# Two-stream transformer block on eight cores: where three query transposes, their copies, and one memset stand in the order of the last attention layer

## The chip, the cores and the metric

The kernel runs on the 8 cores of one Trainium2 chip. Each core takes 4 of the 32 batches and runs the same program on its own data; nothing is exchanged between the cores. The metric is the device time in microseconds (us) of the slowest core.

## The reference, cut to what matters

Two layers follow each other. Layer 0 is a transformer block with self attention (20 heads of 64), cross attention to a context of width 256, and a gated feed-forward part. Layer 1 is the attention that this case is about: 20 heads of width 8, whose keys and values come from the context in two segments, text (tokens 0 to 76) and the rest (77 to 127), each with a softmax of its own; the two outputs are added.

```python
x = layer0(x, ctx)                       # self attention, cross attention, gated feed-forward
text, ip = ctx[:, :77, :], ctx[:, 77:, :]
q = split_heads(x @ Wq.T, 20)            # width 160 = 20 heads x 8
k, v = split_heads(text @ Wk.T, 20), split_heads(text @ Wv.T, 20)
out = merge_heads(attend(q, k, v, 1 / sqrt(8)))
k, v = split_heads(ip @ Wk_ip.T, 20), split_heads(ip @ Wv_ip.T, 20)
out = out + merge_heads(attend(q, k, v, 1 / sqrt(8)))
return out @ Wo.T + bo + x               # x is [32, 128, 160], everything in float32
```

## The kernel before

Every engine has a program written out by hand, with semaphores between them; the order on each engine is the order of the code. TensorE (PE in the profile) runs the matrix products and transposes, VectorE (DVE) maxima, subtractions and sums, ScalarE (ACT) exponentials and most copies out of PSUM, GpSimd (POOL) the elementwise work that nobody else has time for.

The last stage is layer 1. The 4 batches times 5 groups of four heads make 20 windows (W1). Two windows make a round (ROUNDS = 10), and the loop over r on each engine is a pipeline over rounds: in pass r, TensorE makes the scores of round r (`window_scores`, into pS or pAB by turns), transposes the exponentials of round r - 2 (`window_transposes`, line 1111, into the banks pT_ and pY0) and multiplies round r - 3 with the values (`window_values`, into pO). VectorE takes the maxima of the scores (`window_maxima`, line 1430) and subtracts them (`shift`, line 1440); ScalarE takes the exponential (`window_exps`, line 689) and copies the transposed result to SBUF (`turned_copies`, line 684).

The queries of the 20 windows are made in six groups, QGROUPS = 0-3, 4-7, 8-9, 10-11, 12-15, 16-19. A group is transposed by TensorE (`query_transposes(j)`, line 1084) into a PSUM bank, qT_at[j], and copied to SBUF by ScalarE (`query_copy(j)`, line 651). Groups 3, 4 and 5 use the same bank, pY1, so that the transposes of group 4 wait for the copy of group 3, and those of group 5 for the copy of group 4. Before the change these three pairs stand in passes 3, 4 and 5. Group 3's transposes wait for `query_lows` (line 1422) of all four batches on VectorE. The scores of window w wait for the copy of the group that holds w.

Two other things hang on that order. After the fifth window ScalarE copies the finished sums out of pO (`attended_copy(0)`, line 696, pass 5), and the values of window 5, which start a new batch in pO, wait for it. `spread_sums(0)` (TensorE, pass 6) writes into pY1 as well, and so waits for all six query copies.

The keys of layer 1 are split into two parts by GpSimd (`key_halves(b)`, lines 442 and 445) once the last product of layer 0's second attention has been made (o_full) and ScalarE has copied the keys of batch b out of PSUM (`kv_copy(b)`, lines 551 and 552). TensorE transposes the splits (`key_transposes`, line 934). GpSimd also clears the tile vz (line 471), in which `value_parts` later puts the values, and computes the reciprocal roots of the next normalisation (`root`, lines 380 and 382).

SBUF is reused under old names, which is why the profile shows strange ones in layer 1: the query groups are read from strB, V and staging and copied to c_all; the exponentials stand in prob; the transposed exponentials of even rounds in pT, those of odd rounds in oT and V; the masked values in vz; the masked keys in k_hi, k_lo, v_hi, v_lo, q_hi and q_lo. The page's name pY stands for both pY0 and pY1.

Of the kernel before, what the change touches and what calls it, by code (L numbers as in the profile page):

```python
# [65 lines left out]
ROUNDS = W1 // 2  # L66
# [66 lines left out]
def build(nc, x_d, ctx_d, weights_d, rests_d, wo1, wo2, w2, b1_cols, rows, l1_kv, l1_wq, l1_wo, ident_d, mask_d, spread_d, out_d):  # L133
    es = ExitStack()
    with es:
        def sb(name, shape, dt=F32):
            return es.enter_context(nc.sbuf_tensor(name, shape, dt))

        def sem(name):
            return es.enter_context(nc.semaphore(name))  # L140
# [45 lines left out]
        vz = sb("vz", [P, B * CTX + CTX])  # L186
# [68 lines left out]
        def yout(b):  # L255
# [26 lines left out]
        s1_full, mx1_done, sub1_done, e1_done, t1_full, t1_done, av1_full, r1_done, r1_full, o_copied, o1_done, vx_zero = (  # L282
            sem(n) for n in ("s1_full", "mx1_done", "sub1_done", "e1_done", "t1_full", "t1_done", "av1_full", "r1_done",
                             "r1_full", "o_copied", "o1_done", "vx_zero"))
# [74 lines left out]
        def _(pool):  # L359
# [16 lines left out]
            def root(k):  # L376

                n, b0, b1 = PARTS[k]
                pool.wait_ge(mv_ready, B * n + b1)
                pool.tensor_tensor(rstd[:, 0, b0:b1], mv[:, b0:b1, 1], eps_t[:, b0:b1], ALU.add).then_inc(var_eps, 1)  # L380
                pool.wait_ge(var_eps, k + 1)
                pool.tensor_tensor(rstd[:, 1, b0:b1], rstd[:, 0, b0:b1], minus_half[:, b0:b1], ALU.pow).then_inc(rstd_ready, 1)
# [49 lines left out]
            def key_halves(b):  # L432

                if b % 2 == 0:
                    pool.wait_ge(a_done, A_AT["kv", b] + 1)
                else:
                    pool.wait_ge(b_done, B_AT["kv", b] + 1)
                if b >= K_STACKS:
                    pool.wait_ge(kT_full, (Q1 * (b - K_STACKS + 1) - 1) // QGROUP + 1)
                k = kv_raw[b][:, 0:C].rearrange("p (g d) -> p g d", g=Q1).unsqueeze(2).broadcast_to([P, Q1, 2, 32])  # L440
                stack = k_stack[b % K_STACKS]
                pool.tensor_tensor(stack[:, :, 0:4:2, :].bitcast(F32R), k,
                                   zero.unsqueeze(2).unsqueeze(3).broadcast_to([P, Q1, 2, 32]), ALU.add).then_inc(khi_done, 1)
                pool.wait_ge(khi_done, b + 1)
                pool.tensor_tensor(stack[:, :, 1:4:2, :], k, stack[:, :, 0:4:2, :], ALU.subtract).then_inc(k_split, 1)
# [22 lines left out]
                                   head_mask.unsqueeze(2).broadcast_to([P, QH, N]), ALU.mult).then_inc(kbd_done, 1)  # L468

            pool.wait_ge(o_full, UNITS)  # L470
            pool.memset(vz[:, :], 0.0).then_inc(vx_zero, 1)
            for b in range(K_STACKS):
                key_halves(b)
            for k in range(2, 4):
                root(k)
            for b in range(K_STACKS, B):
# [25 lines left out]
        def _(act):  # L502
# [135 lines left out]
            def input_copies(i):  # L638

                act.wait_ge(xT_full, i + 1)  # L640
                t = slice(i * HT, (i + 1) * HT)
                nc.scalar.activation(xT[:, t], x_banks[i][:, 0:HT], ACT.Copy)
                nc.scalar.activation(xTr[:, t], x_banks[i][0:CR, HT:T], ACT.Copy).then_inc(xT_done, 1)
# [42 lines left out]
            def window_exps(r):  # L686
                act.wait_ge(sub1_done, r + 1)
                both = prob1[:, 2 * (r % 2):2 * (r % 2) + 2, :, :]
                nc.scalar.activation(both, both, ACT.Exp).then_inc(e1_done, 1)  # L689

            def attended_copy(b):
                act.wait_ge(av1_full, Q1 * (b + 1))
                if b >= 1:
                    act.wait_ge(o1_done, b)
                if b < B - 1:
                    nc.scalar.activation(v_flat[:, o_at:r_at], pO[:, :], ACT.Copy).then_inc(o_copied, 1)
                else:
                    act.wait_ge(r1_done, B)
                    nc.scalar.activation(o_raw, o1, ACT.Copy).then_inc(o_copied, 1)

            def spread_copy(b):
                act.wait_ge(r1_full, b + 1)
                nc.scalar.activation(r1_raw, r1, ACT.Copy).then_inc(r1_copied, 1)
# [3 lines left out]
            for r in range(ROUNDS + LAG1_V):  # L707
                if r == 1:
                    input_copies(1)
                if r in (5, 8, 10):  # L710
                    attended_copy((5, 8, 10).index(r))
                if 0 <= r - LAG1_T < ROUNDS:
                    turned_copies(r - LAG1_T)
                if r == 2:
                    for b in range(2, B):
                        query_high(b)
                if r in (6, 9, 11):
                    spread_copy((6, 9, 11).index(r))
                if 3 <= r < 6:
                    query_copy(r)  # L720
                if r < ROUNDS:
                    window_exps(r)
            attended_copy(B - 1)

        @block.tensor
        def _(pe):
            def mm(out, l, r, start, stop):
                return nc.tensor.matmul(out, l, r, start=start, stop=stop, skip_group_check=True)  # L728
# [348 lines left out]
            def query_transposes(j):  # L1077
                w0, w1 = QGROUPS[j]
                pe.wait_ge(q_split, (w1 - 1) // Q1 + 1 if j < 3 else B)
                if j in (1, 4, 5):  # L1080
                    pe.wait_ge(qT1_done, j)
                for w in range(w0, w1):
                    b, g = divmod(w, Q1)
                    last = nc.tensor.transpose(qT_at[j][:, (w - w0) * N:(w - w0 + 1) * N],
                                               q_stack[b][:, g, :, :].rearrange("p s d -> p (s d)"), ident[:, :])
                last.then_inc(qT_full, 1)
# [27 lines left out]
            def window_values(w):  # L1114
                b, g = divmod(w, Q1)
                k, first = divmod(g, GROUP_W)
                pe.wait_ge(t1_done, w + 1)
                pe.wait_ge(v1_done, b + 1)
                if g == 0 and b >= 1:
                    pe.wait_ge(o_copied, b)  # L1120
                for h in range(QH):
                    z = (g * QH + h) * 32
                    mm(o1[32 * h:32 * h + 32, k * N:(k + 1) * N], vx[b % 2][:, z:z + 32],
                       pT_pairs[w // 2 % 2][w % 2][:, h * N:(h + 1) * N], g == 0, first == GROUP_W - 1)
                for h in range(QH):
                    last = mm(sums1[32 * h:32 * h + 32, :], sum_cols[:, g * 32:g * 32 + 32],
                              pT_pairs[w // 2 % 2][w % 2][:, h * N:(h + 1) * N], False, g == Q1 - 1)
                last.then_inc(av1_full, 1)
# [15 lines left out]
            def y1_product(b):  # L1144
                if b == 0:
                    pe.wait_ge(wo3_in, 16)
                if b < B - 1:
                    pe.wait_ge(o1_done, b + 1)
                else:
                    pe.wait_ge(x3_done, b)  # L1150
                for k in range(OGROUPS):
                    if b == B - 1:
                        pe.wait_ge(last_done, k + 1)
                    last = mm(y1, oT1[:, b % 2, k, :], wo3[:, k, :], k == 0, k == OGROUPS - 1)
                last.then_inc(y1_full, 1)
# [27 lines left out]
            for r in range(1, ROUNDS + LAG1_V):  # L1183
                if r == 2:
                    input_transposes(1)
                if r < ROUNDS:
                    for i in range(2):
                        window_scores(2 * r + i)
                if r - LAG1_V in SPLIT_ROUNDS:
                    window_values(2 * (r - LAG1_V))  # L1190
                if 0 <= r - LAG1_T < ROUNDS:
                    window_transposes(r - LAG1_T)
                if r == 2:
                    for b in range(2, B):
                        queries(b)
                if 3 <= r < 6:
                    query_transposes(r)
                if r in (6, 9, 11):
                    spread_sums((6, 9, 11).index(r))
                if r in (7, 10):  # L1200
                    y1_product((7, 10).index(r))
                if 0 <= r - LAG1_V < ROUNDS:
                    for i in range(r - LAG1_V in SPLIT_ROUNDS, 2):
                        window_values(2 * (r - LAG1_V) + i)
            y1_product(B - 2)
            spread_sums(B - 1)
            y1_product(B - 1)
# [349 lines left out]
```

## Time and profile before

| what | value |
|---|---|
| median of the runs shown | 237.47 us |
| lowest of the runs shown | 236.87 us |
| the profiled execution's own time | 236.65 us |
| its span on the slowest core (core 7) | 234.9 us |
| spans of the other cores | 232.0 to 234.6 us |
| busy share of the span: PE, DVE, ACT, POOL | 96%, 59%, 62%, 57% |
| granted TensorE clock in the last stage | 1.00 of full speed |

The span runs from the first to the last instruction of a core; the time of the execution has another 1.75 us around it. A busy share is an average over very different stages. In the last 40 us all four engines take turns, so the views that matter are the timelines of the single engines in that stretch, with the idle time before each row and what ended it, and the chain of work that ended last. The ends of TensorE's rows are modelled and overlap the next row's start; the chain gives the step from one start to the next.

### The profile page before, as it was taken

How to read it: one execution, taken by the hardware profiler on the slowest of the kernel's cores; microseconds unless marked ns; L12 is line 12 of the kernel's file. 1: busy time of each engine (PE TensorE's matmuls, PEld its weight loads, DVE VectorE, ACT ScalarE, POOL GpSimd, SP SyncE). 2: the span in 40 equal slices, each digit the busy share in tenths (PEclk: the TensorE clock that was granted, in tenths of full speed). 3: DMA queues.
4: the chain of work that ended last, by engine and by line, in shares of the span. 5: the costliest groups of instructions: out<-in, count | busy, mean ns of one | idle time of the engine just before them, and what ended most of it. 6: DMA issues, size and time to landing. Idle time of an engine off the chain costs nothing.

```text
span 234.9 us, 5411 instructions; the slowest of 8 cores (232.0 to 234.9 us)
## 1 busy us (share of the span) xinstructions
PE 225.6 (96%) x1990; PEld 191.8 (82%) x1990; DVE 138.2 (59%) x299; ACT 145.6 (62%) x485; POOL 133.2 (57%) x148
## 2 busy tenths in 40 slices
PE   6799999999999999999999999999999999899995
PEld 4477898889899988788889989888879997678894
DVE  2817776574657567455547356363483349988913
ACT  2438788694969523578927457393354448897760
POOL 0285599548798864016962905142725999952220
PEclk9999999999999999999999999999999999999999
DMA  5879948701806003000010000000000000000000
GB/s 115 196 173 256 242 128 234 241 7 36 255 21 188 3 0 126 0 3 1 4 42 3 0 3 0 0 4 0 20 0 1 3 0 0 3 0 3 17 18 29
DMA packets 11004, 13.94 MB, mean 59 GB/s; under 512 B 993, under 2 KB 7778, under 8 KB 10978
## 3 DMA queue, kind: packets, MB, share of 16 engines
q1 hardware_dynamic: 10832, 13.53, 21.2%
q8 instruction: 16, 0.26, 0.4%
q10 hardware_dynamic: 146, 0.07, 0.1%
q14 instruction: 10, 0.08, 0.1%
HBM read 13.27 MB, written 0.33 MB: 58 GB/s over the span
## 4 chain that ended last, share of the span: by engine, by line
PE 81%; DVE 6%; POOL 5%; ACT 3%; DMA 2%; issue 1%; SPq 0%; POOLq 0%; DVEq 0%; ACTq 0%
PE pAB L728 23%; PE pS L728 16%; PE pY L728 13%; PE pO L728 10%; PE pT_ L728 7%; PE pO L858 3%; PE pT_ L858 3%; PE pT_ L1111 2%; DMA xc<-in_x 2%; PE pY L1111 1%; POOL q_rest L372 1%; POOL prob L399 1%; POOL q_lo L372 1%; ACT prob L540 1%; DVE nmx L1282 1%
## 5 line engine op out<-in xcount | busy, mean ns | idle before, releaser
L399 POOL TENSOR_TENSOR prob<-prob,rden 128x512 f32<-128x512 f32 x40 | 41.0, 1040 | 50.6 <-DVE rden L1290 50.2
L540 ACT ACTIVATE prob<-pAB,nmx 128x128 f32<-128x128 f32 x80 | 28.1, 379 | 6.5 <-DVE nmx L1282 6.5
L540 ACT ACTIVATE prob<-pS,nmx 128x128 f32<-128x128 f32 x80 | 28.5, 426 | 0.0
L540 ACT ACTIVATION_READ_ACCUMULATOR prob<-pS,nmx 128x1 f32 x80 | 21.4, 267 | 0.0
L1282 DVE TENSOR_REDUCE nmx<-pAB 128x4 f32<-128x512 f32 x20 | 12.9, 685 | 9.6 <-PE pAB L728 9.6
L540 ACT ACTIVATION_READ_ACCUMULATOR prob<-pAB,nmx 128x1 f32 x80 | 17.5, 218 | 0.0
L1277 DVE COPY kT<-pAB 128x512 f32<-128x512 f32 x10 | 6.9, 692 | 15.9 <-PE pAB L728 15.9
L531 ACT ACTIVATE pT<-pO 128x512 f32<-128x512 f32 x10 | 6.0, 604 | 13.6 <-PE pO L858 13.6
L689 ACT ACTIVATE prob<-prob 128x1024 f32<-128x1024 f32 x10 | 10.6, 1062 | 5.6 <-DVE prob L1440 5.6
L1277 DVE COPY kT<-pS 128x512 f32<-128x512 f32 x9 | 6.2, 690 | 12.8 <-PE pS L728 12.6
L531 ACT ACTIVATE vz<-pO 128x512 f32<-128x512 f32 x10 | 6.0, 598 | 11.9 <-PE pO L858 11.9
L1282 DVE TENSOR_REDUCE nmx<-pS 128x4 f32<-128x512 f32 x20 | 13.3, 672 | 0.0
L372 POOL TENSOR_TENSOR q_lo<-staging,q_hi 128x640 fp32r<-128x640 f32 (+2 forms) x7 | 9.5, 1357 | 4.8 <-ACT q_hi L505 4.7
L858 PE MATMUL pO<-ident,prob 128*128 128x128 f32 x80 | 12.1, 273 | 0.2 <-POOL prob L399 0.2
L858 PE MATMUL pT_<-ident,prob 128*128 128x128 f32 x80 | 12.1, 273 | 0.0
L728 PE MATMUL pAB<-n_hi,q_hi 128*128 128x256 f32 (+1 forms) x30 | 11.6, 386 | 0.3 <-ACT q_hi L505 0.2
L1301 DVE COPY oT<-pT_ 128x512 f32<-128x512 f32 x10 | 6.9, 692 | 8.4 <-PE pT_ L728 8.4
L728 PE MATMUL pAB<-kT,qT 64*128 64x128 f32 x160 | 11.6, 284 | 0.2 <-ACT qT L526 0.2
L728 PEld LDWEIGHTS pAB<-kT,qT 64*128 64x128 f32 x160 | 9.7, 187 | 2.4 <-issue 1.4
L728 PE MATMUL pY<-strB,oT 128*128 128x160 f32 x72 | 11.7, 305 | 0.0
L728 PE MATMUL pY<-strA,oT 128*128 128x160 f32 x72 | 11.6, 304 | 0.0
L728 PE MATMUL pT_<-pT,V 128*64 128x128 f32 x160 | 10.9, 279 | 0.3 <-DVE vz L1295 0.3
(303 smaller groups left out, 690.9 us busy)
## 6 DMA issues: line engine op xcount, KB each, us to landing
staging<-in_k SPq DMA_DIRECT2D x5, 320.0 KB, 4.3
staging<-in_v SPq DMA_DIRECT2D x4, 320.0 KB, 3.4
staging<-in_q SPq DMA_DIRECT2D x3, 320.0 KB, 5.7
strA<-in_wo SPq DMA_DIRECT2D x1, 800.0 KB, 8.2
strB<-in_wo SPq DMA_DIRECT2D x1, 800.0 KB, 7.3
staging<-in_q_rest SPq DMA_DIRECT2D x3, 240.0 KB, 5.6
row<-in_rows SPq DMA_DIRECT2D x1, 640.0 KB, 9.5
staging<-in_w SPq DMA_DIRECT2D x2, 320.0 KB, 2.9
```

What stands on the lines that cost most here:

```text
L372: pool.tensor_tensor(lo, values, hi, ALU.subtract).then_inc(lo_done[i % SLOTS], 1)
L399: pool.tensor_tensor(v, v, rden[:, u % 2, hh, :].unsqueeze(2).broadcast_to([P, B, N]), ALU.mult).then_inc(norm_done, 1)
L531: nc.scalar.activation(pT_of[p % 2][1], pX[1][:, :], ACT.Copy).then_inc(turned[1], 1)
L540: last = nc.scalar.activation(prob[:, u % 2, hh, b * N:(b + 1) * N], duo[u % 2][hh][:, b * N:(b + 1) * N], ACT.Exp, bias=nmx[:, u % 2, hh, ...
L689: nc.scalar.activation(both, both, ACT.Exp).then_inc(e1_done, 1)
L728: return nc.tensor.matmul(out, l, r, start=start, stop=stop, skip_group_check=True)
L858: last = nc.tensor.transpose(pX[hh][:, b * N:(b + 1) * N], prob[:, u % 2, hh, b * N:(b + 1) * N], ident[:, :])
L1111: last = nc.tensor.transpose(pT1[i][:, h * N:(h + 1) * N], prob1[:, w % 4, h, :], ident[:, :])
L1277: nc.vector.tensor_copy(kT[:, p % 2, :], bank[:, :]).then_inc(ka_done, 1)
L1282: nc.vector.tensor_reduce(nmx[:, u % 2, hh, :], duo[u % 2][hh][:, :].rearrange("p (b n) -> p b n", b=B), AX.X, ALU.max, negate=True).then_ ...
L1301: nc.vector.tensor_copy(oT_of[p], pX[p % 2][:, :]).then_inc(o_done, 1)
```

## The change

Three moves, all of them in the order of the code. On TensorE, in passes 3, 4 and 5, `query_transposes(r)` goes from between the transposes and the values of the pass to behind the values. On ScalarE, in the same passes, `query_copy(r)` goes from ahead of `window_exps(r)` to behind it. On GpSimd, the memset of vz goes from ahead of the first two `key_halves` to behind them. No instruction is added or removed.

```diff
             pool.wait_ge(o_full, UNITS)
-            pool.memset(vz[:, :], 0.0).then_inc(vx_zero, 1)
             for b in range(K_STACKS):
                 key_halves(b)
+            pool.memset(vz[:, :], 0.0).then_inc(vx_zero, 1)
...
                 if r in (6, 9, 11):
                     spread_copy((6, 9, 11).index(r))
+                if r < ROUNDS:
+                    window_exps(r)
                 if 3 <= r < 6:
                     query_copy(r)
-                if r < ROUNDS:
-                    window_exps(r)
...
-                if 3 <= r < 6:
-                    query_transposes(r)
                 if r in (6, 9, 11):
                     spread_sums((6, 9, 11).index(r))
...
                 if 0 <= r - LAG1_V < ROUNDS:
                     for i in range(r - LAG1_V in SPLIT_ROUNDS, 2):
                         window_values(2 * (r - LAG1_V) + i)
+                if 3 <= r < 6:
+                    query_transposes(r)
```

TensorE, passes 3 and 4, as a difference between the orders before and after. L1111 are the transposes of the exponentials, the pO rows the values, L1084 the query transposes of group 3 (two from V) and group 4 (three from V and one from staging), the pS row the scores of windows 8 and 9.

```order
+L728 MATMUL pO<-pT,vz 32x128 x4
+L728 MATMUL pO<-pT,mask 32x128 x4
+L728 MATMUL pO<-pT,vz 32x128 x4
+L728 MATMUL pO<-pT,mask 32x128 x4
 L1084 MATMUL pY<-ident,V 128x128 x2
-L728 MATMUL pO<-pT,vz 32x128 x4
-L728 MATMUL pO<-pT,mask 32x128 x4
-L728 MATMUL pO<-pT,vz 32x128 x4
-L728 MATMUL pO<-pT,mask 32x128 x4
 L728 MATMUL pS<-q_hi,c_all 128x512 x2
```

The values of windows 0 and 1 now come first, and group 3's transposes stand directly ahead of the scores of windows 8 and 9. In pass 4 the same happens to group 4 and the values of windows 2 and 3.

ScalarE, passes 3 to 5, as a difference. L684 copies transposed exponentials, L651 is the query copy of groups 3, 4 and 5, L689 the exponential, L696 the copy of the finished sums.

```order
+L689 ACTIVATE prob<-prob 128x1024
 L651 ACTIVATE c_all<-pY 128x256
-L689 ACTIVATE prob<-prob 128x1024
 L684 ACTIVATE pT<-pT_ 128x512
 L684 ACTIVATE pT<-pY 128x512
+L689 ACTIVATE prob<-prob 128x1024
 L651 ACTIVATE c_all<-pY 128x512
-L689 ACTIVATE prob<-prob 128x1024
 L696 ACTIVATE V<-pO 128x512
```

Each of the three exponentials now stands ahead of the query copy of its pass; the copy of group 4 stands directly ahead of the copy of the finished sums.

## Rows read from the trace of the kernel before

**Rows 1.** Page, part 4: the chain that ended last, shares by engine.
```profile
PE 81%; DVE 6%; POOL 5%; ACT 3%; DMA 2%; issue 1%; SPq 0%; POOLq 0%; DVEq 0%; ACTq 0%
```
**Rows 2.** Timeline of PE, core 7: start us, us, instruction, [idle before, releaser].
```profile
172.51 0.60 PE L934 MATMUL pS<-ident,qT 128*128 128x128 f32 x4
...
201.03 0.60 PE L1111 MATMUL pY<-ident,prob 128*128 128x128 f32 x4
202.44 0.44 PE L1084 MATMUL pY<-ident,V 128*128 128x128 f32 x2 [0.81 <-DVE staging L1422]
```
**Rows 3.** Chain in order of time, 202 to 212 us: start us, us, what.
```profile
202.88 1.01 PE pO L728 x32
203.89 0.66 PE pS L728 x2
...
204.99 0.44 PE pY L1111 x4
...
206.87 0.66 PE pAB L728 x2
...
208.11 0.59 PE pT_ L1111 x4
...
209.13 0.44 PE pY L1084 x4
209.57 0.57 PE pO L728 x16
210.14 0.66 PE pS L728 x2
...
211.68 0.67 PE pY L728 x6
```
**Rows 4.** Timeline of ACT, core 7, columns as in the timeline of PE.
```profile
165.99 0.30 ACT L552 ACTIVATE kT<-pAB 128x160 f32<-128x160 f32 x1
...
200.23 0.59 ACT L684 ACTIVATE pT<-pY 128x512 f32<-128x512 f32 x1
...
202.76 0.63 ACT L684 ACTIVATE V<-pY 128x512 f32<-128x512 f32 x1
203.24 0.42 ACT L651 ACTIVATE c_all<-pY 128x256 fp32r<-128x256 f32 x1
204.81 1.06 ACT L689 ACTIVATE prob<-prob 128x1024 f32<-128x1024 f32 x1 [1.15 <-DVE prob L1440]
...
206.73 0.60 ACT L651 ACTIVATE c_all<-pY 128x512 fp32r<-128x512 f32 x1
207.21 1.07 ACT L689 ACTIVATE prob<-prob 128x1024 f32<-128x1024 f32 x1
208.17 0.60 ACT L696 ACTIVATE V<-pO 128x512 f32<-128x512 f32 x1
```
**Rows 5.** Timeline of DVE, core 7: the subtractions of rounds 4 and 5.
```profile
205.89 1.27 DVE L1440 TENSOR_TENSOR prob<-pS,nmx 128x616 f32<-128x616 f32 x2
...
209.17 1.29 DVE L1440 TENSOR_TENSOR prob<-pAB,den 128x616 f32<-128x616 f32 x2 [0.31 <-PE pY L1111]
```
**Rows 6.** Timeline of POOL, core 7: memset, last key split, first root.
```profile
164.55 1.16 POOL L471 MEMSET vz<- 128x1280 f32 x1 [4.37 <-PE pO L728]
...
168.09 0.86 POOL L445 TENSOR_TENSOR kT<-kT 128x320 f32<-128x320 f32 x1
169.81 0.26 POOL L380 TENSOR_TENSOR rstd<-mv,eps_t 128x2 f32<-128x2 f32 x1 [0.85 <-DVE mv L1230]
```
**Rows 7.** Windows, core 7: stretch, length, busy PE PEld DVE ACT POOL, clock, DMA.
```profile
201.00:203.00 2.00, 1.19 (x16) 0.78 (x18) 1.64 (x4) 2.00 (x5) 2.00 (x3) 1.00 0.00 0
203.00:207.00 4.00, 4.00 (x79) 3.29 (x72) 4.00 (x8) 2.85 (x6) 4.00 (x5) 1.00 0.01 4
```
**Rows 8.** Windows, core 6, near the start of the program.
```profile
9.00:10.00 1.00, 0.74 (x2) 0.45 (x3) 0.97 (x2) 1.00 (x4) 0.18 (x1) 1.00 0.86 216
10.00:13.00 3.00, 3.00 (x8) 2.32 (x8) 0.36 (x1) 1.97 (x4) 2.63 (x4) 0.51 0.98 214
```

## Prediction, made before the result was known

> **What bounds the kernel now.** I read the chain that ended last first, because a busy share says nothing about one stage. TensorE carries 81% of it [rows 1], so what counts is where TensorE stands still and who let it go. In the last stage the timeline of TensorE shows one such place: a pass's transposes begin at 201.03 and are all issued 0.44 later (the step that four transposes take, row 204.99 of the chain), at 201.47; the next instruction starts at 202.44 and had waited for VectorE [rows 2, 3]. That instruction is the transpose of query group 3, whose input VectorE finishes only then. So 0.97 us of issue time is lost (the timeline says 0.81, since it counts from the modelled end). From 202.44 the chain steps from one TensorE row to the next, and row 211.68 still starts where the one before ends [rows 3]: what TensorE loses or gains there is carried to the end, as long as nobody else becomes late.
>
> Then I looked at the engines around it. VectorE is busy 4.00 of 4.00 us between 203 and 207 [rows 7]: it sets its own pace there, and TensorE running ahead does not make it faster. ScalarE has a hole: after group 3's copy at 203.24 it waits 1.15 us for VectorE's subtraction before the exponential of round 3 at 204.81 [rows 4].
>
> **The memset on GpSimd: nothing.** It takes 1.16 us [rows 6]. Moved, it lets the first split start at 164.55 instead of 165.7. But the reader of that split, TensorE's key transposes, starts at 172.51 without waiting [rows 2], while the last of the two splits ends at 168.95 already now (168.09 + 0.86) [rows 6]. Nothing is gained. Can it lose? The second split needs ScalarE's copy, which ends at 166.29 [rows 4], 0.1 later than the first split would end; so the same three pieces end near 169.1. Queued behind them is the first root, which waits for VectorE until 169.81 [rows 6]. The cover is 0.7 us; without it up to 1.16 us would reach the normalisation. I take 0.
>
> **Query transposes behind the values: minus 0.97.** At 201.47 TensorE now finds the values of windows 0 and 1. They read ScalarE's copies of round 0, the last of which ends at 200.82 (200.23 + 0.59) [rows 4]. They take 1.01 [rows 3], to 202.48, and by then VectorE has let group 3 go (202.44). The wait is covered whole. Group 3's two transposes take 0.22 (half of the four in row 204.99) to 0.44 (this row, behind its wait); I take 0.3. The scores of windows 8 and 9 then start at 202.8 instead of 203.89: TensorE is 1.1 ahead. Scores 0.66, transposes of round 2 0.88 (twice 0.44), to 204.3; their bank is freed by a copy that ends at 203.39 (202.76 + 0.63) [rows 4], in time. Values of round 1: 1.01, to 205.3.
>
> **Query copies behind the exponentials: what becomes late next.** Three waits, each found by asking who reads the copy.
>
> First, group 4's transposes use the bank that group 3's copy empties. That copy was done at 203.66. Now it stands behind the exponential of round 3, which cannot start before 204.81 since VectorE is full. Exponentials hold ScalarE for 0.96 (207.21 to 208.17); so the copy runs from 205.77, takes 0.42, and ends at 206.19 [rows 4]. TensorE has been ready since 205.3: it waits 0.9 us, starts at about 206.23, needs 0.44, and reaches the scores of windows 10 and 11 at 206.67. Before, it reached them at 206.87 [rows 3]. Of 1.1 us 0.2 is left. The new wait is almost the old one, three us later.
>
> Second, the values of window 5 need the copy of the finished sums. ScalarE reached that at 208.17, behind the exponential of round 4. Now group 4's copy lies between them; its step is 0.48 (206.73 to 207.21), so the sums are copied at 208.65 and ready at 209.25 [rows 4]. The exponential before it stays at 207.21: VectorE's subtraction of round 4 starts at 205.89 and takes 1.27 [rows 5] in any case. TensorE: scores 0.66, values of window 4 0.57 (as row 209.57), transposes of round 3 0.59 + 0.44, from 206.67 to 208.93 [rows 3]. It used to fill the time with group 5's transposes (0.44 at 209.13); those stand behind the values now. So it waits 0.36, to 209.29, then 0.57 and 0.44: the scores of windows 12 and 13 come at 210.30, not 210.14. TensorE is 0.16 behind.
>
> Third, the spread of the sums in pass 6 needs all query copies. Group 5's is now behind the exponential of round 5. VectorE's subtraction of round 5 waits for TensorE's transposes [rows 5], now at 208.93 + 0.04; with 1.29 it ends at 210.26, the exponential goes from 210.30, the copy from 211.26, to 211.86 (0.60). TensorE arrives at 211.68 + 0.16 = 211.84 and starts at 211.90, instead of 211.68 [rows 3]. Behind: 0.22. Pass 6 on, the program is the old one, and the rows run on behind one another.
>
> **Sum.** The scores at 206.87 gain 0.2, the second wait turns that into minus 0.16, the third into 0.22 us lost. Own time of the profiled execution 236.65 + 0.2 = 236.9. The runs shown have their lowest at 236.87 and their median at 237.47; the three readings 236.65, 236.87, 237.47 average 237.0. I forecast 237.2. What the rows leave open is how long TensorE needs to get going after a wait: two transposes took 0.44 behind one, 0.22 in a stream, so 0 to 0.2 for each of three new waits. And a copy may be 0.1 faster than taken. Bounds of the change: 0.1 us gained to 0.8 lost.
>
> **Rivals.**
> *The freed time is kept.* The first new wait is the whole of it: if group 3's copy were done by 205.3, TensorE would keep up to 0.97, and with the later two waits some 0.5. Time 235.7 to 236.2. It needs VectorE's subtraction of round 3 to end 0.9 us sooner. Against it: VectorE's 4.00 of 4.00. For it: 1.15 us of hole on ScalarE, which something might use. Chance 0.17.
>
> *More is lost.* One copy delayed by more than I count would push the transposed copies, which stand behind the query copies on ScalarE, and with them all the values of that pass; another 0.6 to 1.0 us, 237.9 to 238.3. Against it: those copies had 0.6 to 1 us of slack where I followed them. Chance 0.10.
>
> *Slower, by the clock.* Core 6 shows near its start a stretch of 3.00 us at a granted 0.51, the lower level of 1.2 GHz, behind a microsecond with TensorE busy 0.74 [rows 8]. Such a stretch costs 3.00 x 0.49 = 1.5 us. If the new waits at 205 and 209 brought one, the time would be 237.2 + 1.5 = 238.7; it takes over three such stretches to lose 4.7 us, 2% of the time. Against it: between 201 and 203 TensorE was busy 1.19 of 2.00 and was granted 1.00 throughout [rows 7], the 2.4 GHz level, and no new wait is longer than the one it replaces. Chance 0.05.
> The Trainium skill speaks for this rival: "TensorE: Matmul & The Clock Gate", section "A second HAM failure mode: psum-queue depth-cycling", says that short, frequent idles between groups of matmuls that cycle through PSUM banks can make the clock swing between its two levels. By that rule one idle traded for three would cost what core 6's stretch costs, or more; the row of 201 to 203 does not bear it out here.
>
> *The edit does nothing at all*, 0.0 us, lies within my own bounds.
>
> **How the numbers follow.** Chances: forecast 0.68 (236.6 to 238.1: readings from 236.65 to 237.47, changes of minus 0.1 to 0.8), freed time kept 0.17, more lost 0.10, clock 0.05. The range 236.2 to 238.4 holds the first and the third, and the edge of the second. A measurement of this kernel can tell about 2%, 4.7 us, from no change. No case but several falls of the clock reaches that: faster 0.01, same 0.97, slower 0.02.
>
> **What would show it.** In the profile after: no wait for VectorE ahead of the values near 201.5 on core 7; a wait of about 0.9 us ahead of group 4's transposes with ScalarE's query copy as releaser; one of 0.3 to 0.4 ahead of the values of window 5, released by the copy of the finished sums; ScalarE's copy of group 3 directly behind the exponential at 205.8; VectorE's subtractions of rounds 3 and 4 where they were. On GpSimd the root still released by VectorE. I am wrong if the first of these waits is missing or under 0.4 us, if the chain leaves TensorE for long after 212, or if the granted clock falls below 1.00 between 201 and 228.

## The result, and the profile after

The changed kernel takes 237.52 us at the median of 20 runs (lowest 237.04), the kernel before 236.89 us at the median of 20. The ratio is 1.0027, 95% interval [1.0017, 1.0037]: 0.63 us slower, far below the 2% that would count, but clear of the noise. The profiled execution has its longest span on core 3, 235.5 us, against 234.9 us on core 7 before.

The two profiled cores reach this stage 0.10 us apart, by the clock of the span. VectorE's subtraction of round 4 starts at 205.99 here and at 205.89 before [rows 5], and TensorE's transposes at 201.12 against 201.03 [rows 2]; so 0.10 us is taken off the times after when they are compared.

Timeline of TensorE after, core 3; columns as in [rows 2], the bracket is the idle time before a row and what ended it:

```profile
201.65 0.42 PE L728 MATMUL pO<-pT,vz 128*32 128x128 f32 x8
...
202.66 0.44 PE L1084 MATMUL pY<-ident,V 128*128 128x128 f32 x2
202.86 0.71 PE L728 MATMUL pS<-q_hi,c_all 128*128 128x512 f32 x2
...
206.39 0.52 PE L1084 MATMUL pY<-ident,V 128*128 128x128 f32 x3 [0.93 <-ACT c_all L651]
...
206.77 0.71 PE L728 MATMUL pAB<-q_lo,c_all 128*128 128x512 f32 x2
...
209.48 0.43 PE L728 MATMUL pO<-pT,vz 128*32 128x128 f32 x8 [0.40 <-POOL vz L458]
...
210.46 0.71 PE L728 MATMUL pS<-k_hi,c_all 128*128 128x512 f32 x2
...
211.44 0.60 PE L1111 MATMUL pY<-ident,prob 128*128 128x128 f32 x4
212.13 0.91 PE L728 MATMUL pY<-V,spread 128*128 128x128 f32 x6
212.96 0.43 PE L728 MATMUL pO<-oT,vz 128*32 128x128 f32 x8
```

The same places in the timeline of TensorE before, core 7 (the chain of [rows 3] shows most of them a little later, which will matter below):

```profile
203.82 0.73 PE L728 MATMUL pS<-q_hi,c_all 128*128 128x512 f32 x2
...
206.80 0.73 PE L728 MATMUL pAB<-q_lo,c_all 128*128 128x512 f32 x2
...
210.07 0.73 PE L728 MATMUL pS<-k_hi,c_all 128*128 128x512 f32 x2
...
211.52 0.83 PE L728 MATMUL pY<-V,spread 128*128 128x128 f32 x6
212.28 0.42 PE L728 MATMUL pO<-oT,vz 128*32 128x128 f32 x8
```

The old wait of 0.81 us for VectorE is gone: the values of windows 0 and 1 fill it (201.65). In its place stand 0.93 us ahead of group 4's transposes and 0.40 us ahead of the values of window 5, and a third wait ahead of the spread of the sums that does not show in the idle column; it is sized from the starts further down. Read down the two lists, with 0.10 taken off:

| TensorE starts | before | after | moved |
|---|---|---|---|
| scores of windows 8 and 9 | 203.82 | 202.76 | -1.06 |
| scores of windows 10 and 11 | 206.80 | 206.67 | -0.13 |
| scores of windows 12 and 13 | 210.07 | 210.36 | +0.29 |
| spread of the first sums | 211.52 | 212.03 | +0.51 |
| values of window 6 | 212.28 | 212.86 | +0.58 |

From there the two kernels run the same order at the same pace, and the 0.58 us goes through to the end: TensorE's last group of products starts at 231.32 before and at 232.00 after, again 0.58 later with 0.10 taken off.

ScalarE after, core 3. L689 is the exponential, L651 the query copy, L696 the copy of the finished sums:

```profile
204.91 1.06 ACT L689 ACTIVATE prob<-prob 128x1024 f32<-128x1024 f32 x1 [1.43 <-DVE prob L1440]
205.88 0.37 ACT L651 ACTIVATE c_all<-pY 128x256 fp32r<-128x256 f32 x1
...
208.27 0.58 ACT L651 ACTIVATE c_all<-pY 128x512 fp32r<-128x512 f32 x1
208.74 0.59 ACT L696 ACTIVATE V<-pO 128x512 f32<-128x512 f32 x1
...
210.44 1.06 ACT L689 ACTIVATE prob<-prob 128x1024 f32<-128x1024 f32 x1
211.40 0.58 ACT L651 ACTIVATE c_all<-pY 128x512 fp32r<-128x512 f32 x1
```

Group 3's transposes are issued by 203, but their copy runs at 205.88, behind an exponential that waited 1.43 us for VectorE; before, it ran at 203.24 in that hole [rows 4]. The Trainium skill says in "PSUM — Partial Sum Buffer", section "Engine vs sequencer instructions", that ScalarE's queue is strict FIFO; the trace agrees, since a copy that could have run for over two us did not pass the waiting exponential.

VectorE after, core 3, the subtractions of rounds 4 and 5, which answer to [rows 5]:

```profile
205.99 1.28 DVE L1440 TENSOR_TENSOR prob<-pS,nmx 128x616 f32<-128x616 f32 x2
...
209.12 1.29 DVE L1440 TENSOR_TENSOR prob<-pAB,den 128x616 f32<-128x616 f32 x2 [0.31 <-PE pY L1111]
```

Round 4 stands where it was, as VectorE is full; round 5 is 0.15 earlier, with TensorE. GpSimd after, core 3, the moved memset, the first root, and the values of batch 2:

```profile
168.07 1.16 POOL L473 MEMSET vz<- 128x1280 f32 x1
169.91 0.26 POOL L380 TENSOR_TENSOR rstd<-mv,eps_t 128x2 f32<-128x2 f32 x1 [0.68 <-DVE mv L1230]
...
208.23 1.15 POOL L458 TENSOR_TENSOR vz<-V,mask 128x96 f32<-128x96 f32 x4 [0.83 <-PE pO L728]
```

The memset ends at 169.23, and the root still waits 0.68 us for VectorE. Last, the windows after on core 3, columns as in [rows 7]:

```profile
201.10:203.10 2.00, 2.00 (x41) 1.63 (x40) 1.64 (x4) 2.00 (x5) 2.00 (x3) 1.00 0.00 0
203.10:207.10 4.00, 3.07 (x48) 2.47 (x47) 4.00 (x8) 2.57 (x5) 4.00 (x5) 1.00 0.01 4
```

TensorE's idle time has moved from the first stretch into the second, and VectorE is busy 4.00 of 4.00 as before. The granted clock stays at 1.00.

### The profile page after: what moved, and what is told of

It is laid out like the page before. It is cut to its first block, busy times and chain, and to the rows that moved or that the text cites. A ratio compares the mean times of both kernels' runs of the same rounds, so it can differ in the third digit from the quotient of the medians.

```text
span 235.5 us, 5412 instructions; the slowest of 8 cores (231.7 to 235.5 us)
## 1 busy us (share of the span) xinstructions
PE 225.2 (96%) x1990; PEld 191.4 (81%) x1990; DVE 138.4 (59%) x299; ACT 146.0 (62%) x485; POOL 133.2 (57%) x148
## 4 chain that ended last, share of the span: by engine, by line
PE 79%; DVE 7%; POOL 6%; ACT 3%; issue 2%; DMA 2%; SPq 0%; POOLq 0%; DVEq 0%; ACTq 0%
PE pAB L728 22%; PE pS L728 15%; PE pY L728 13%; PE pO L728 10%; PE pT_ L728 7%; PE pO L858 3%; PE pT_ L858 3%; DMA xc<-in_x 2%; DVE prob L1440 2%; POOL q_rest L372 1%; POOL prob L399 1%; POOL q_lo L372 1%; PE pT_ L1111 1%; ACT prob L540 1%; PE pY L1111 1%
## 5 line engine op out<-in xcount | busy, mean ns | idle before, releaser
L689 ACT ACTIVATE prob<-prob 128x1024 f32<-128x1024 f32 x10 | 10.6, 1060 | 5.5 <-DVE prob L1440 5.2
```

## The experiments

The theory: each of the three late copies on ScalarE puts a wait on TensorE, and the waits hide behind one another, so that only the last one that is left, in the changed kernel the one at the spread of the sums, sets the end. Its rivals: the waits add up; the order on TensorE itself costs; the memset costs. Ratios are against the kernel before. Beside the ratio I take one number from each profile: how long after VectorE's subtraction of round 4 TensorE starts the values of window 6 (before: 212.28 - 205.89 = 6.39 us; after: 212.96 - 205.99 = 6.97 us). It covers only what lies between these two rows, on one core of one execution; the ratio covers the rest. Line numbers shift by two or four where an edit adds lines.

**TensorE's move alone.**

```diff
-                if 3 <= r < 6:
-                    query_transposes(r)
...
+                if 3 <= r < 6:
+                    query_transposes(r)
```

> Only TensorE's move is made: the query transposes of groups 3, 4 and 5 stand behind the values, ScalarE and GpSimd keep their old order. Theory (the copies behind the exponentials give the gain back): the wait of 0.97 us at 202.4 goes; group 3's copy runs at about 203 and group 4's transposes do not wait; the values of window 5 wait about 1.0 us for the copy of the finished sums, which still comes behind the exponential of round 4, so most of the gain goes there; 0.1 to 0.4 us faster than before, ratio 0.998 to 1.000. Rival (each change of TensorE from the narrow value products to transposes costs, and ScalarE's order costs nothing): slower by the 0.6 us of the whole change, ratio 1.0027.

Measured: ratio 0.9996 [0.9985, 1.0006]; distance 212.12 - 205.93 = 6.19 us, 0.20 less than before. TensorE on core 4:

```profile
205.33 0.55 PE L1084 MATMUL pY<-ident,V 128*128 128x128 f32 x3
...
208.94 0.43 PE L728 MATMUL pO<-pT,vz 128*32 128x128 f32 x8 [0.83 <-ACT V L696]
...
212.12 0.42 PE L728 MATMUL pO<-oT,vz 128*32 128x128 f32 x8
```

and, in the same run, ScalarE's copy of the finished sums and VectorE's subtraction of round 4:

```profile
208.20 0.60 ACT L696 ACTIVATE V<-pO 128x512 f32<-128x512 f32 x1
...
205.93 1.27 DVE L1440 TENSOR_TENSOR prob<-pS,nmx 128x616 f32<-128x616 f32 x2
```

Group 4's transposes do not wait and start 1 us ahead of after, yet the values of window 5 stand still for 0.83 us, since the copy of the finished sums comes behind the exponential of round 4 as ever, and group 5's transposes, which used to fill this time, now stand behind the values. The gain of about a microsecond is real, and all but 0.20 us of it is lost again at the next place that hangs on ScalarE. The rival that the order on TensorE makes the 0.63 us is out: the interval ends at 1.0006. With TensorE's move in place, ScalarE's move then costs 6.97 - 6.19 = 0.78 us.

**ScalarE's move alone.**

```diff
-                if 3 <= r < 6:
-                    query_copy(r)
                 if r < ROUNDS:
                     window_exps(r)
+                if 3 <= r < 6:
+                    query_copy(r)
```

> Only ScalarE's move is made: the copies of groups 3, 4 and 5 stand behind the exponentials of their passes, TensorE and GpSimd keep their old order. Theory: the wait at 202.4 stays; group 4's transposes, which stand ahead of the values again, wait another 0.9 us for group 3's copy (206.3 instead of 205.4), and the spread of the sums waits for group 5's copy, 0.4 to 0.6 more; 1.3 to 1.7 us slower, ratio 1.0055 to 1.007. Rival (the loss is TensorE's order): no change, ratio 1.000.

Measured: ratio 1.0086 [1.0068, 1.0104], 2.0 us slower; distance 215.26 - 207.08 = 8.18 us, 1.79 more than before. TensorE on core 7:

```profile
203.63 0.44 PE L1084 MATMUL pY<-ident,V 128*128 128x128 f32 x2 [0.81 <-DVE staging L1422]
...
207.47 0.52 PE L1084 MATMUL pY<-ident,V 128*128 128x128 f32 x3 [0.85 <-ACT c_all L651]
...
214.42 0.91 PE L728 MATMUL pY<-V,spread 128*128 128x128 f32 x6 [0.50 <-ACT c_all L651]
215.26 0.42 PE L728 MATMUL pO<-oT,vz 128*32 128x128 f32 x8
```

and the copy of the finished sums on ScalarE, and VectorE's subtraction:

```profile
210.41 0.60 ACT L696 ACTIVATE V<-pO 128x512 f32<-128x512 f32 x1 [0.48 <-PE pO L728]
...
207.08 1.27 DVE L1440 TENSOR_TENSOR prob<-pS,nmx 128x616 f32<-128x616 f32 x2
```

Old wait and new waits stand in one kernel. Here they do add up, 0.85 and 0.50, because nothing between them was late anyway: the copy of the finished sums itself waits for TensorE. Both numbers lie above the 1.3 to 1.7 us that were expected; two hand-overs from ScalarE and the restart at the spread, as they are sized below, would account for some 0.3 us, an estimate. The two halves of the change, -0.1 and +2.0 us by their ratios, do not sum to its 0.63: TensorE's order is what makes ScalarE's order bearable.

**GpSimd's move alone.**

```diff
-            pool.memset(vz[:, :], 0.0).then_inc(vx_zero, 1)
             for b in range(K_STACKS):
                 key_halves(b)
+            pool.memset(vz[:, :], 0.0).then_inc(vx_zero, 1)
```

> Only GpSimd's move is made: the memset stands behind the first two key splits. Theory: nothing, ratio 1.000 within the interval; the first root still waits for VectorE, and TensorE's key transposes do not wait. Rival (the memset now delays the roots or the normalisation): up to the 0.6 us of the whole change, ratio 1.0027.

Measured: ratio 0.9993 [0.9976, 1.0010]; distance 212.25 - 205.85 = 6.40 us, as before. The distance begins behind the normalisation and can't show a delay there; the trace can. The memset ends at 169.11, and the root starts at 169.79 after 0.68 us of waiting for VectorE, as in the changed kernel; the key transposes start at 172.49, before at 172.51 [rows 2]. The memset is worth nothing that these runs can tell, and the rival of a delayed normalisation as the cause of the 0.63 us is out.

**Only group 3 behind the values.**

```diff
-                if 3 <= r < 6:
+                if 4 <= r < 6:
                     query_transposes(r)
...
+                if r == 3:
+                    query_transposes(r)
```

> Only the transposes of query group 3 go behind the values; those of groups 4 and 5, all copies and the memset stay where they were. Theory: the wait of 0.97 us goes, group 4's transposes find the bank empty, and group 5's transposes still cover most of the copy of the finished sums, behind which 0.4 to 0.5 us of waiting is left at the values of window 5; 0.5 to 0.7 us faster than before, ratio 0.997 to 0.998. Rival (whatever TensorE gains it loses to VectorE, which is full until 207): no change, ratio 1.000.

Measured: ratio 0.9978 [0.9967, 0.9989]; distance 211.87 - 206.07 = 5.80 us, 0.59 less than before. TensorE on core 2:

```profile
204.35 0.49 PE L1084 MATMUL pY<-ident,V 128*128 128x128 f32 x3
...
208.10 0.60 PE L1084 MATMUL pY<-ident,staging 128*128 128x128 f32 x4
209.09 0.43 PE L728 MATMUL pO<-pT,vz 128*32 128x128 f32 x8 [0.39 <-ACT V L696]
...
211.87 0.43 PE L728 MATMUL pO<-oT,vz 128*32 128x128 f32 x8
```

and VectorE's subtraction of round 4:

```profile
206.07 1.28 DVE L1442 TENSOR_TENSOR prob<-pS,nmx 128x616 f32<-128x616 f32 x2
```

This is the good part of the change by itself, 0.5 us faster. Group 5's transposes (208.10) are back where they cover the copy of the sums, and the wait there is 0.39 instead of 0.83 us with all three groups moved. VectorE being full until 207 does not forbid the gain.

**The changed kernel, with one copy at a time ahead of its exponential again.** The edit, here for group 3 (j = 3; the other two runs have 4 and 5):

```diff
+                if r == 3:
+                    query_copy(r)
                 if r < ROUNDS:
                     window_exps(r)
-                if 3 <= r < 6:
+                if 3 <= r < 6 and r != 3:
                     query_copy(r)
```

> The changed kernel with one thing undone: group 3's copy stands ahead of its exponential again. Chain theory (one late copy hides behind another): the wait of 0.93 us ahead of group 4's transposes goes, but the copy of the finished sums still stands behind the exponential of round 4 and group 4's copy, so the wait at the values of window 5 grows from 0.4 to about 1.3 us and takes all of it; only the wait at the spread of the sums becomes shorter. 0.25 to 0.4 us slower than the kernel before, ratio 1.001 to 1.0018. Additive rival (the three waits add up): 0.3 us faster than before, ratio 0.9988.

Measured: ratio 1.0017 [1.0003, 1.0031]; distance 212.96 - 206.23 = 6.73 us, 0.34 more than before. TensorE on core 3:

```profile
205.60 0.55 PE L1086 MATMUL pY<-ident,V 128*128 128x128 f32 x3
...
209.71 0.43 PE L730 MATMUL pO<-pT,vz 128*32 128x128 f32 x8 [1.30 <-ACT V L696]
...
212.96 0.43 PE L730 MATMUL pO<-oT,vz 128*32 128x128 f32 x8
```

and the copy of the sums on ScalarE, and VectorE's subtraction:

```profile
208.98 0.59 ACT L696 ACTIVATE V<-pO 128x512 f32<-128x512 f32 x1
...
206.23 1.28 DVE L1442 TENSOR_TENSOR prob<-pS,nmx 128x616 f32<-128x616 f32 x2
```

A wait of 0.93 us is taken away and the distance shrinks by 0.24 us only (0.58 to 0.34): the wait at window 5 grows from 0.40 to 1.30. The additive rival (faster than before) is out; the expected 1.3 us is what the row shows. At the spread nothing is left to wait for: TensorE is there at 212.12 (211.68 + 0.44) and starts at 212.12, so in this run the wait at window 5 sets the end.

> The changed kernel with group 4's copy ahead of its exponential again. Chain theory: the copy of the finished sums comes only 0.2 us earlier, since group 4's copy must still wait for its late transposes, and what is gained at the values of window 5 goes at the spread of the sums, whose copy hangs on VectorE's subtraction of round 5; 0.5 to 0.65 us slower than before, ratio 1.002 to 1.0028, as the whole change. Additive rival: the wait at window 5 is gone, 0.1 to 0.2 us slower, ratio 1.0005 to 1.001.

Measured: ratio 1.0021 [1.0007, 1.0036]; distance 213.23 - 206.27 = 6.96 us, the same as with the whole change. TensorE on core 0:

```profile
209.56 0.43 PE L730 MATMUL pO<-pT,vz 128*32 128x128 f32 x8 [0.21 <-ACT V L696]
...
212.40 0.91 PE L730 MATMUL pY<-V,spread 128*128 128x128 f32 x6 [0.27 <-ACT c_all L651]
213.23 0.43 PE L730 MATMUL pO<-oT,vz 128*32 128x128 f32 x8
```

and VectorE's subtraction of round 4:

```profile
206.27 1.28 DVE L1442 TENSOR_TENSOR prob<-pS,nmx 128x616 f32<-128x616 f32 x2
```

The wait at window 5 halves, and the wait at the spread, invisible in the idle column after, comes out at 0.27 (by the starts 0.43, as sized below, against 0.25 after): it takes all that was gained. The ratio alone would not rule out the upper end of the additive rival; the two rows do.

> The changed kernel with group 5's copy ahead of its exponential again. Both theories: the spread of the sums no longer waits, and TensorE runs into it without a restart; 0.2 to 0.35 us slower than before, ratio 1.0009 to 1.0015, so about half of the loss of the whole change sits at this one place, though the wait itself was only about 0.1 us. Rival (a wait costs its length and nothing more): ratio 1.002.

Measured: ratio 1.0002 [0.9983, 1.0021]; distance 212.35 - 205.70 = 6.65 us, 0.26 more than before. TensorE on core 2:

```profile
211.59 0.83 PE L730 MATMUL pY<-V,spread 128*128 128x128 f32 x6
212.35 0.43 PE L730 MATMUL pO<-oT,vz 128*32 128x128 f32 x8
```

and VectorE's subtraction of round 4:

```profile
205.70 1.28 DVE L1442 TENSOR_TENSOR prob<-pS,nmx 128x616 f32<-128x616 f32 x2
```

The two waits ahead stay as they were (0.93 and 0.40), the spread runs on without one, and more than half of the 0.58 us is back. The interval is too wide to tell the ratios that the theory and its rival expected apart; the trace, 0.26 us, is what was expected. Why so much is back is another matter: the expectation took this wait for 0.1 us, but by the starts it was 0.25, so that of the 0.32 us that came back 0.25 is the wait's own length and only 0.07 the restart behind it.

**A version that beats both: group 3 behind the values, and the copy of the sums ahead of the exponential of round 4.** The diff is against the run with group 3 alone.

```diff
-                if r in (5, 8, 10):
+                if r in (8, 10):
                     attended_copy((5, 8, 10).index(r))
...
                 if 3 <= r < 6:
                     query_copy(r)
+                if r == 4:
+                    attended_copy(0)
                 if r < ROUNDS:
                     window_exps(r)
```

> Only group 3's transposes go behind the values, as in the run with this alone, and the copy of the finished sums goes ahead of the exponential of round 4. Theory: the 0.4 us that the values of window 5 still waited there is gone; 0.8 to 1.0 us faster than before, ratio 0.996 to 0.9966. Rival (the exponential of round 4, now 0.5 us later, delays the copies of round 3 and with them the transposes of round 4): no more than with group 3 alone, ratio 0.9978.

Measured: ratio 0.9965 [0.9949, 0.9980], 0.8 us faster than before; distance 211.53 - 206.08 = 5.45 us, 0.94 less. TensorE on core 5:

```profile
208.63 0.42 PE L730 MATMUL pO<-pT,vz 128*32 128x128 f32 x8
...
211.53 0.43 PE L730 MATMUL pO<-oT,vz 128*32 128x128 f32 x8
```

and the copy of the sums on ScalarE, and VectorE's subtraction:

```profile
207.40 0.61 ACT L696 ACTIVATE V<-pO 128x512 f32<-128x512 f32 x1
...
206.08 1.28 DVE L1444 TENSOR_TENSOR prob<-pS,nmx 128x616 f32<-128x616 f32 x2
```

With group 3 alone the same copy ran at 208.35, on a clock that differs by 0.01 from this one. TensorE has no wait left in its idle column between 201 and 211, and nearly the whole 0.97 us of the first reading is in hand. The rival, that the later exponential would push the rest back, is out: the first copy of round 3 starts at 208.82, with group 3 alone at 208.83. Next in line at the spread is VectorE: its reciprocal of the sums ends at 210.61 in this run, and the spread starts 0.05 later, at 210.66.

## Why the prediction was right and where it was wrong

**The mechanism was right.** Each of the steps that the prediction told stands in the trace after: the old wait covered whole by the values; VectorE's subtractions where they were; group 3's copy at 205.78 on the clock of before (predicted 205.77); 0.93 us of waiting ahead of group 4's transposes (predicted 0.9), from 206.29 (206.23); the copy of the sums at 208.64 (208.65); the memset without effect. How closely the end of the first wait was hit is in part luck, since two errors go against each other there: the copy took 0.37 us, not 0.42, and the way from its end to TensorE's start 0.14, not 0.04. Undoing the copies one by one shows that the waits hide behind one another.

**The size of the sum was wrong: 0.22 us against 0.63 measured, 0.58 in the trace.** The step that failed is the third wait, sized at 0.06 us where it was 0.25: "TensorE arrives at 211.68 + 0.16 = 211.84 and starts at 211.90, instead of 211.68". The copy on which it hangs ended at 211.88, 0.02 later than predicted (211.86). Three things were mis-sized on top of it:

- 0.16 us: two clocks were mixed. The chain of waits puts the spread at 211.68, because there a row begins where the row before it ends by the model, so the chain is not a list of starts. In the timeline before, the spread had started at 211.52, 0.16 ahead of that modelled end, and 0.44 behind the start of the row before it (211.08): that is how rows follow in a stream. So the spread went from 211.52 to 212.03, and the wait was 0.25 us: the transposes ahead of it were issued by 211.78 (their row starts at 211.44; plus 0.44, less 0.10).
- 0.11 us: from the end of ScalarE's copy to TensorE's start I counted 0.04, about what VectorE's hand-over took at 202.44. ScalarE's took 0.14: the copy of group 3 ends at 206.25 and TensorE starts at 206.39.
- 0.07 us: the six products of the spread held TensorE for 0.83 us behind a wait (212.13 to 212.96), 0.76 in a stream (211.52 to 212.28). In two runs whose release came just as TensorE was there they took 0.84 (212.12 to 212.96, group 3's copy in front again) and 0.87 (210.66 to 211.53, the last run), so this price does not go by the length of the wait; what causes it is not shown.

0.22 + 0.16 + 0.11 + 0.02 + 0.07 = 0.58. The second wait was mis-sized from the same two causes: the scores of windows 12 and 13 came 0.29 us late, not 0.16. That is no term of the sum, since TensorE then had to wait at the spread in any case. My bounds for the change, 0.1 gained to 0.8 lost, had room for it under "how long TensorE needs to get going", but the value I took was at the lower end, against the only row that showed a restart.

**The number put forward was a second slip.** The sum said 0.2 us slower, but 237.2 lies below the 237.47 that was shown as the median, so that as a forecast of direction it said faster; measured is 0.63 us slower. The 0.2 was added to the average of three readings, 237.0. Twenty runs of the kernel before have their median at 236.89, so the 237.47 was a high reading and the average was 0.1 too high; the term on top of it was 0.4 too small. That 237.52 still lies in the range 236.2 to 238.4 is owed to the width of the range, since the readings shown differed among themselves by more than the change.

**The rivals.** The freed time kept, 235.7 to 236.2: not in this change. Its condition, that VectorE's subtraction comes sooner, was not needed: the run with group 3 alone (ratio 0.9978) keeps 0.5 us with VectorE where it was. What stood against it was that the copies went along and that groups 4 and 5 moved too; TensorE's move alone keeps 0.20 us in the trace. More is lost, 237.9 to 238.3: no; behind the transposed copies, at the transposes of round 3 and the values, no wait stands after that is put down to them. The clock: TensorE was busy 3.07 of 4.00 us between 203.10 and 207.10 and 2.4 GHz stayed granted, 1.00, although the first new wait was longer than the one it replaced (0.93 against 0.81 in the idle column), which the prediction had excluded. The rule cited for it, "TensorE: Matmul & The Clock Gate", section "A second HAM failure mode: psum-queue depth-cycling" of the Trainium skill, is not borne out by idles of this size here.

## What to carry to other kernels

A wait that is covered is a gain only as far as the next wait of the same engine; look for every reader of what the moved instruction writes, and undo a change part by part before it is thrown away, since a good half (here 0.5 us) can hide under a bad one. On an engine that runs its queue in order, work that is ready must not be put behind an instruction that waits for a full engine: the hole of over a microsecond ahead of the exponential was the place for the copy. When a step of a chain is to become a wait, take its start from the timeline and not from the chain, and the hand-over from a row of the same two engines.

## What the runs showed of the hardware

The hand-over to TensorE differs by engine: 0.14 us behind ScalarE (206.25 to 206.39 after; 208.80 to 208.94 with TensorE's move alone), 0.05 behind VectorE (row 202.44 of [rows 2], whose input ended at 202.39; 210.61 to 210.66 in the last run).

Behind a row of four transposes the idle column of TensorE is short by about 0.16 us, since it counts from a modelled end (0.60 long, where the next row of a stream starts after 0.44): the old wait reads 0.81 where the starts give 0.97, and the wait of 0.25 at the spread, of which 0.09 would be left, does not appear at all.

The name of a releaser can be wrong. After, the values of window 5 are put down to GpSimd (vz, line 458), whose four products end at 209.38. The code has no wait of window 5 on those: they are for batch 2. The copy of the sums ends at 209.33, and 0.15 later TensorE starts, the hand-over that ScalarE shows elsewhere; in the run with TensorE's move alone the same instruction is put down to that copy.
